# Gate/up banks and row scaling in the merged stage and the expert loop of a fused attention and mixture-of-experts kernel

## What was changed

In slots 0 to 5 the units use two pairs of banks in turn, so that a unit's gate and up products wait for the reads of the unit before the last one. The sum of two gate weights is made at the end of slot 0 and no longer as VectorE's first step. In the expert loop VectorE does all 8 row products; the squares of blocks 5 and 11 of every chunk go to ScalarE. From the ninth chunk on, scores have two more pairs of buffers, in rows that are dead by then.

```diff
--- before.py
+++ after.py
@@ -1303,7 +1303,10 @@
-        scb = [x2TR[:, FIRST_SHARED:FIRST_SHARED + HALF, :], shared_w[:, 0:HALF * W].rearrange("p (e w) -> p e w", e=HALF)]
+        scores_first = [x2TR[:, FIRST_SHARED:FIRST_SHARED + HALF, :], shared_w[:, 0:HALF * W].rearrange("p (e w) -> p e w", e=HALF)]
+        SPARE = CHUNKS // 2
+        scores_late = [[dead_rows[:, (2 * b + h) * HALF * W:(2 * b + h + 1) * HALF * W].rearrange("p (e w) -> p e w", e=HALF)
+                        for h in range(2)] for b in range(2)]
...
+        EARLY_UNITS = PER_SLOT * ARGUED
...
+        BY_ACT = (KE // 2 - 1, KE - 1)
+
+        def scores_of(e, h):
+            return scores_first[h] if e < SPARE else scores_late[e % 2][h]
...
+        def gate_up_banks(m):
+
+            other = m % 2 == 1 and m < EARLY_UNITS
+            return (bank_s if other else [gate_one, up_one]), (m - 1 if m <= EARLY_UNITS else m)
...
+                    elif e < SPARE:
+                        sp.wait_ge(s_scaled, NE * (e - 1) + HALF * h + HALF)
+                    elif e < SPARE + 2:
+                        sp.wait_ge(s_C, 2 * CHUNKS)
+                        sp.wait_ge(s_U, 2 * CHUNKS)
                     else:
-                        sp.wait_ge((s_near, s_far)[h], HALF * e)
+                        sp.wait_ge(s_scaled, NE * (e - 2) + HALF * h + HALF)
...
-                last_experts_scaled(0)
                 for s in range(EXPERT, N_SLOTS):
-                    e = s - EXPERT
...
-                    if some(e + 1):
-                        last_experts_scaled(e + 1)
...
+                def squared_by_act(e, k):
+                    act.wait_ge(s_relu, KA * e + ORDER.index(k) + 1)
+                    nc.scalar.activation(hid[(KE * e + k) % (LAG + 1)], relu[k % LAG], ACT.Square).then_inc(s_asq, 1)
...
-                v.wait_ge(d_w, 16 * 8)
-                nc.vector.tensor_tensor(wg_k[:], wg_k[:], wg_v[:], ALU.add).then_inc(s_wsum, 1)
...
-                def first_expert_scaled(e, k):
-
+                def rows_scaled(e, k):
+
+                    h = k // HALF
                     if k == 0:
                         v.wait_ge(d_row[e % 3], 16 * (e // 3) + 16)
-                        v.wait_ge(d_sc[0], 16 * e + 16)
-                    nc.vector.tensor_tensor(xsc[e % 2][:, k, :], scb[0][:, k, :], xeb[e % 3], ALU.mult).then_inc(s_near, 1)
+                    if k % HALF == 0:
+                        v.wait_ge(d_sc[e % 2][h], 16 * (e // 2) + 16)
+                    nc.vector.tensor_tensor(xsc[e % 2][:, k, :], scores_of(e, h)[:, k % HALF, :], xeb[e % 3],
+                                            ALU.mult).then_inc(s_scaled, 1)
...
                     shared_added(down_unit(s, 2))
+                    if s == 0:
+                        v.wait_ge(d_w, 16 * 8)
+                        nc.vector.tensor_tensor(wg_k[:], wg_k[:], wg_v[:], ALU.add).then_inc(s_wsum, 1)
...
-                        if SPREAD <= at < SPREAD + HALF and some(e + 1):
-                            first_expert_scaled(e + 1, at - SPREAD)
+                        if SPREAD <= at < SPREAD + NE and some(e + 1):
+                            rows_scaled(e + 1, at - SPREAD)
...
-                    wait(pe, s_hm, m)
-                    nc.tensor.matmul(gate_one[:], sg[:, j * P:(j + 1) * P], xT, start=True, stop=True).then_inc(s_gate, 1)
-                    wait(pe, s_hid, m)
-                    nc.tensor.matmul(up_one[:], su[:, j * P:(j + 1) * P], xT, start=True, stop=True).then_inc(s_up, 1)
+                    (gate_bank, up_bank), read = gate_up_banks(m)
+                    wait(pe, s_hm, read)
+                    nc.tensor.matmul(gate_bank[:], sg[:, j * P:(j + 1) * P], xT, start=True, stop=True).then_inc(s_gate, 1)
+                    wait(pe, s_hid, read)
+                    nc.tensor.matmul(up_bank[:], su[:, j * P:(j + 1) * P], xT, start=True, stop=True).then_inc(s_up, 1)
```

More of the change, by code:

```diff
@@ L1344, in program @@
         s_eup = sem("e_up_multiplied"); s_relu = sem("e_relu"); s_esq = sem("e_squared"); s_ssq = sem("e_shared_squared")
-        s_near = sem("e_first_experts_scaled"); s_far = sem("e_last_experts_scaled")
+        s_scaled = sem("e_rows_scaled"); s_asq = sem("e_squared_by_act")
         s_eout = sem("e_down_multiplied"); s_y = sem("e_out_ready"); d_y = [sem(f"e_stored{b}") for b in range(2)]
-        d_row = [sem(f"e_rows_loaded{k}") for k in range(3)]; d_sc = [sem(f"e_scores_loaded{h}") for h in range(2)]
+        d_row = [sem(f"e_rows_loaded{k}") for k in range(3)]; d_sc = [[sem(f"e_scores_loaded{b}{h}") for h in range(2)] for b in range(2)]
         s_estage = sem("l_expert_weights_staged")
@@ L1367, in hid_bank, with by_vector @@
             return ring[n % len(ring)], n + 1 - back
+        BY_ACT = (KE // 2 - 1, KE - 1)
+        def scores_of(e, h):
+            return scores_first[h] if e < SPARE else scores_late[e % 2][h]
+        def by_vector(e, k):
+            return (KE - len(BY_ACT)) * e + k + 1 - sum(a <= k for a in BY_ACT)
         def sum_bank(e):
@@ L1506, in load_rows @@
                         sp.wait_ge(s_eup, KA * (e - 2))
-                        sp.wait_ge(s_near, HALF * (e - 2))
-                        sp.wait_ge(s_far, HALF * (e - 2))
+                        sp.wait_ge(s_scaled, NE * (e - 2))
                     sp.wait_ge(d_xst[e % 2], 16 * (e // 2) + 16)
@@ L1515, in load_scores @@
                         sp.wait_ge(s_ecast, 2)
+                    elif e < SPARE:
[3 more added lines that the diff above has]
+                        sp.wait_ge(s_U, 2 * CHUNKS)
                     else:
-                        sp.wait_ge((s_near, s_far)[h], HALF * e)
+                        sp.wait_ge(s_scaled, NE * (e - 2) + HALF * h + HALF)
                     sp.wait_ge(d_scst, 16 * RC * (e // RC) + 16 * RC)
                     source = scores_d[e, HALF * h:HALF * h + HALF].rearrange("e t n -> (e t n)")
-                    sp.dma_start(scb[h], source.rearrange("(o e w) -> o e w", o=1, e=HALF).to_broadcast([P, HALF, W])).then_inc(d_sc[h], 16)
+                    sp.dma_start(scores_of(e, h), source.rearrange("(o e w) -> o e w", o=1, e=HALF).to_broadcast([P, HALF, W])).then_inc(d_sc[e % 2][h], 16)
                 def store_out(e):
@@ L1693, in expert_weights_cast @@
                     nc.gpsimd.tensor_copy((up_w, dn_w)[which][:], staged).then_inc(s_ecast, 1)
[L1695 to L1702, removed]
                 def expert_constants():
@@ L1753, in gate_tanh @@
                     wait(act, s_hm, m)
-                    nc.scalar.activation(th[:], gate_one[:], ACT.Tanh, scale=0.5).then_inc(s_th, 1)
+                    nc.scalar.activation(th[:], gate_up_banks(m)[0][0][:], ACT.Tanh, scale=0.5).then_inc(s_th, 1)
                 def ctx_out(c):
@@ L1849, in relu_out @@
                     if k < KE:
-                        wait(act, s_esq, KE * e + k + 1 - LAG)
+                        if k >= LAG or e > 0:
+                            before, of = (k - LAG) % KE, e - (k < LAG)
+                            if before in BY_ACT:
+                                act.wait_ge(s_asq, len(BY_ACT) * of + BY_ACT.index(before) + 1)
+                            else:
+                                act.wait_ge(s_esq, by_vector(of, before))
                         nc.scalar.activation(relu[k % LAG], hid_bank(n)[0], ACT.Relu).then_inc(s_relu, 1)
@@ L1899, in _ @@
                         relu_out(s - EXPERT, at)
+                        if at > 0 and ORDER[at - 1] in BY_ACT:
+                            squared_by_act(s - EXPERT, ORDER[at - 1])
+                        if at == KA - 1 and ORDER[at] in BY_ACT:
+                            squared_by_act(s - EXPERT, ORDER[at])
                         if at in (0, 4, 6, 10) and some(new):
@@ L1933, in gated_up @@
                     wait(v, s_hid, m)
-                    nc.vector.scalar_tensor_tensor(hm[:], th[:], 1.0, gate_one[:], ALU.add, ALU.mult).then_inc(s_hm, 1)
+                    nc.vector.scalar_tensor_tensor(hm[:], th[:], 1.0, gate_up_banks(m)[0][0][:], ALU.add, ALU.mult).then_inc(s_hm, 1)
                     v.wait_ge(s_hm, m + 1)
                     v.wait_ge(s_up, m + 1)
-                    nc.vector.tensor_tensor(hidden[m % 2][:], up_one[:], hm[:], ALU.mult).then_inc(s_hid, 1)
+                    nc.vector.tensor_tensor(hidden[m % 2][:], gate_up_banks(m)[0][1][:], hm[:], ALU.mult).then_inc(s_hid, 1)
                 def shared_added(m):
@@ L2091, in routing @@
                     nc.vector.tensor_tensor(scores[:], scores[:], ehit[:], ALU.mult).then_inc(s_scored, 1)
-                def first_expert_scaled(e, k):
+                def rows_scaled(e, k):
+                    h = k // HALF
                     if k == 0:
                         v.wait_ge(d_row[e % 3], 16 * (e // 3) + 16)
-                        v.wait_ge(d_sc[0], 16 * e + 16)
-                    nc.vector.tensor_tensor(xsc[e % 2][:, k, :], scb[0][:, k, :], xeb[e % 3], ALU.mult).then_inc(s_near, 1)
```

(17 more changed lines are left out.)

## The program it belongs to

```python
# end of the first layer, for the last 6 of 16 chunks: shared part of the first expert block
shared = silu(x @ sg) * (x @ su) @ sd                 # sg, su: 128 x 1024, sd: 1024 x 128
# second layer: gates of the mLSTM attention, with x = [q, k, v], here k = v = ctx
ig, fg = x @ igate_kernel + igate_bias, x @ fgate_kernel + fgate_bias
...
# then the last expert block: 8192 rows, 8 experts, top 2, 176 hidden
routed_in = xf[token_ids] * scores_sorted[:, None]
h = square(relu(routed_in.astype(bf16) @ w_up[seg].T))    # per expert
routed_out = h @ w_down[seg].T
out = combined.sum(axis=1) + square(relu(xf @ shared_w_up.T)) @ shared_w_down.T
```

## Where the time went without the edit

| what | value |
|---|---|
| time, median of 3 runs | 1638.95 us (1635.85 to 1646.46) |
| profiled execution | 1638.61 us, span 1636.9 us |
| TensorE matmul, busy in the span | 1439.0 us (88%) |
| VectorE | 947.2 us (58%) |
| ScalarE | 749.5 us (46%) |
| GpSimd | 728.5 us (45%) |
| GpSimd's row products (L1702): idle before them until the scores' DMA | 55.6 us, 6 times |
| first matmul of the last phase, of the expert loop's `sup` products (L2305) | 974.4 us, 1328.1 us |

### Profiler output for the unedited kernel

One profiled execution on the slowest core, in us unless ns is written; L12 is line 12 of the kernel. 1 busy time (PEld: TensorE's weight loads), 2 busy tenths in 40 slices (PEclk: granted clock), 3 DMA queues, 4 the chain that ended last, 5 costly groups with the idle time before them and its releaser, 6 DMA issues. The chain is left out here.

```text
span 1636.9 us, 32042 instructions
## 1 busy us (share of the span) xinstructions
PE 1439.0 (88%) x11918; PEld 965.7 (59%) x11918; DVE 947.2 (58%) x2467; ACT 749.5 (46%) x1991; POOL 728.5 (45%) x842
## 2 busy tenths in 40 slices
PE   5989999999987999999999967699989777978677
PEld 3545555555544666659889854466666555645444
DVE  4677777777664522223323323446756588797887
ACT  4756766766743322222222213334444354545454
POOL 2143444344323277763444444224655464764332
PEclk9999999999987999999999988989988777887889
DMA  4200100010003410101222212243434452444342
GB/s 148 88 27 21 34 27 26 29 34 21 8 8 141 154 50 14 51 16 44 84 85 65 67 36 93 65 145 115 131 98 135 136 177 99 163 136 150 137 186 78
DMA packets 120346, 135.96 MB, mean 83 GB/s; under 512 B 22216, under 2 KB 90996, under 8 KB 116096
## 3 DMA queue, kind: packets, MB, share of 16 engines
q1 hardware_dynamic: 113536, 123.31, 23.4%
q0 software_dynamic: 6656, 10.61, 2.1%
HBM read 91.73 MB, written 45.30 MB: 84 GB/s over the span
## 5 line engine op out<-in xcount | busy, mean ns | idle before, releaser
L745 PE MATMUL quad<-whhT,hT 128*128 128x384 f32 x384 | 156.9, 534 | 0.0
L915 POOL DMA_INDIRECT dispatched<-x2R,scatterR x128 | 124.8, 975 | 42.7 <-issue 41.0
L1671 POOL TENSOR_TENSOR fac<-ms,minus_half 128x32 f32<-128x32 f32 x16 | 88.1, 5504 | 118.1 <-DVE ms L2033 118.1
L1143 POOL DMA_INDIRECT choice_out<-eout,home x80 | 80.6, 1007 | 131.6 <-DVE eout L1185 116.5
L1025 DVE TENSOR_TENSOR hidden<-quad,silu 128x512 f32<-128x512 f32 x80 | 55.3, 691 | 134.6 <-ACT silu L929 134.3
L298 POOL TENSOR_SCALAR rs<-sq_sum 128x4 f32<-128x4 f32 x48 | 12.6, 263 | 251.1 <-ACT squares L393 251.1
L1194 DVE TENSOR_TENSOR ehid<-quad,esilu 128x512 f32<-128x512 f32 x80 | 55.3, 691 | 119.3 <-ACT esilu L1167 119.3
L1167 ACT ACTIVATE esilu<-quad 128x512 f32<-128x512 f32 x80 | 47.8, 597 | 162.6 <-PE quad L1219 162.6
L929 ACT ACTIVATE silu<-quad 128x512 f32<-128x512 f32 x80 | 47.8, 597 | 162.0 <-PE quad L1068 162.0
L1057 PEld LDWEIGHTS pair_s<-shared_w,hidden 128*128 128x128 f32 x640 | 84.0, 192 | 38.5 <-issue 36.1
L1851 ACT ACTIVATE ct<-quad 128x512 bf16<-128x512 f32 x132 | 76.0, 596 | 45.6 <-PE quad L2311 25.7
(11 more groups left out here) (357 smaller groups left out, 3687.8 us busy)
## 6 DMA issues: line engine op xcount, KB each, us to landing
x2TR<-scores_by_expert SPq DMA_DIRECT2D x16, 1024.0 KB, 4.7
shared_w<-scores_by_expert SPq DMA_DIRECT2D x16, 1024.0 KB, 7.1
choice_out<-clear SPq DMA_DIRECT2D x16, 512.0 KB, 8.1
both<-choice_out SPq DMA_DIRECT2D x16, 512.0 KB, 3.8
dispatched<-x2TR SPq DMA_DIRECT2D x13, 400.0 KB, 4.7
xg<-dispatched SPq DMA_DIRECT2D x40, 130.0 KB, 2.2
pin<-in_ctx_dram SPq DMA_DIRECT2D x64, 64.0 KB, 2.4
xin<-in_x_dram SPq DMA_DIRECT2D x16, 256.0 KB, 2.8
```

Source lines behind the costliest of these rows:

```text
L745: nc.tensor.matmul(gates[:, j, P:4 * P], turned[:, j * P:(j + 1) * P], whhT[:], start=False, stop=False, skip_group_check=True)
L915: nc.gpsimd.indirect_dma_start(out=dispatched, out_offset=bass.IndirectOffsetOnAxis(ap=scatterR[:, k, t:t + 1], axis=0), in_=x2R[:, t, :], ...
L1143: nc.gpsimd.indirect_dma_start(out=choice_out, out_offset=bass.IndirectOffsetOnAxis(ap=home[r % GROUPS][:, t:t + 1], axis=0), in_=eout[r % ...
L1671: nc.gpsimd.tensor_tensor(fac[:].rearrange("p (j h) -> p j h", h=NH), ms[:].rearrange("p (j h) -> p j h", h=NH), minus_half[:, 0:NH].unsqu ...
```

## A guess before measuring

The prediction took VectorE to set the expert loop's end, with TensorE close behind. It added about 45 us there (3 us by 16 chunks) and 6 us in slots 0 to 5, about 50 us in all: 1590 us, range 1562 to 1624.

## On the chip

The kernel now needs 3.0% less time.

The kernel after takes 1591.08 us (median of 4 runs, 1588.74 to 1594.60) against 1641.03 us for the kernel before on the same chip: a ratio of 0.9697, 95% interval 0.9659 to 0.9735, about 50 us less. The profiled execution took 1590.5 us.

A forecast was written before the change was run, and what follows sets the result against it.

The forecast's parts named there:

- The sum: Whole kernel: about 45 us from the expert loop and 6 us from slots 0 to 5, about 50 us won.
- added work: Expert loop, VectorE: four more row products (2.7 us) less two squares (0.8 us), 1.9 us more a chunk.
- The merged stage: Slots 0 to 5: products run ahead into waits, but the step order remains; about 1 us a slot, 6 us won.
- The slowing: Expert loop: beside GpSimd's 5.57 us of products some four VectorE operations lose about 1.07 us each; 4.3 us a chunk won.
- The waits for scores: Expert loop: GpSimd's waits for the scores' DMA, holding back up products and head factor, mostly go; 1 us a chunk.
- The net: Expert loop: slowing and waits won, less VectorE's added work, give 3 us by 16 chunks, about 45 us.

## Review

### Why the prediction was right, and where its terms were off

The forecast was 1590 us, faster; the kernel took 1591.08 us. The main cause was named rightly: GpSimd's elementwise products on SBUF tiles held VectorE up, and taking them away was worth more than the products cost VectorE. This is shown by one run: with four such products a chunk put back on GpSimd, for nobody's use, and all else as in the kernel after, the time went from 1591.08 to 1642.05 us. That the forecast came within 2 us of the measured time is luck in part, since its terms were off in both directions.

The Trainium skill, "SBUF — State Buffer", section "SBUF: two separate sides", says that GpSimd and VectorE share a pair of SBUF ports under an exclusive lock, and that of a VectorE operation with two SBUF inputs and a GpSimd operation that reads SBUF the one that starts first blocks the other for its whole length. The traces agree for the products: 0.68 us became 1.75 us, and 61 VectorE operations ran over 0.1 us longer in the expert loop of the kernel before than in the kernel after, beside 64 GpSimd products.

**The sum.** As they stand, the terms for a chunk (4.3 us of slowing and 1 us of waits won, 1.9 us of added work lost) give 3.4 us, 54 us by 16 chunks, and with the merged stage's 6 us 60 us. The forecast took 3 us a chunk, which by 16 is 48 us, and wrote about 45. So its 50 us lie below its own terms.

**The merged stage: 6 us forecast.** Right in kind, a little low. The forecast was that products run ahead into waits and that about 1 us a slot is won. A slot went from 13.99 to 12.56 us, 1.43 us, and slots 0 to 5 took 7.5 us less in the trace. With this part alone the kernel took 1629.04 us beside 1637.90.

**The slowing: 4.3 us a chunk forecast.** The mechanism was right and the term too large. It took four slowed operations of 1.07 us in every chunk; the rows that it read show two (1.75 and 1.48 us) beside one set of GpSimd's four products, and only some later chunks show four. For the loop as a whole, the groups of VectorE's operations in the kernel before show this (line, operation, tiles, count | busy us, mean ns | idle before):

```profile
L2104 DVE TENSOR_TENSOR qn<-ct 128x512 bf16<-128x512 bf16 x96 | 49.7, 531 | 6.5 <-ACT ct L1851 4.4
L2104 DVE TENSOR_TENSOR ct<-ct 128x512 bf16<-128x512 bf16 x48 | 25.6, 534 | 20.0 <-ACT ct L1851 19.7
L2106 DVE TENSOR_TENSOR srelu<-srelu 128x512 f32<-128x512 f32 x32 | 25.4, 794 | 23.4 <-ACT srelu L1854 23.1
L2098 DVE TENSOR_TENSOR late<-x2TR 128x512 bf16<-128x512 f32 x20 | 24.1, 1215 | 0.0
L2098 DVE TENSOR_TENSOR both<-x2TR 128x512 bf16<-128x512 f32 x24 | 22.8, 951 | 0.0
L2104 DVE TENSOR_TENSOR ckT<-ct 128x512 bf16<-128x512 bf16 x48 | 22.4, 466 | 2.1 <-ACT ct L1851 0.6
...
L2098 DVE TENSOR_TENSOR late<-x2TR,xeb_third 128x512 bf16<-128x512 f32 x12 | 11.4, 949 | 0.0
...
L2098 DVE TENSOR_TENSOR both<-x2TR,xeb_third 128x512 bf16<-128x512 f32 x8 | 6.5, 815 | 0.0
```

and in the kernel after:

```profile
L2129 DVE TENSOR_TENSOR qn<-ct 128x512 bf16<-128x512 bf16 x80 | 32.9, 420 | 3.1 <-ACT ct L1865 1.5
L2131 DVE TENSOR_TENSOR srelu<-srelu 128x512 f32<-128x512 f32 x32 | 22.0, 687 | 28.1 <-ACT srelu L1868 28.1
...
L2120 DVE TENSOR_TENSOR both<-x2R,x2TR 128x512 bf16<-128x512 f32 x24 | 16.3, 688 | 0.0
```

At the means of after, the kernel before's 192 squares would take 80.6 us and not 97.7, its 64 row products 44.0 and not 64.8, its 32 shared squares 22.0 and not 25.4. That is 41.3 us. Steps of the routing and the attention were held too: 31 operations of 128x128 on two tiles took 18.9 us and take 9.3 us, and three casts of 128x128 took 2.7 us and take 0.7 us. In all about 53 us, 3.3 us a chunk.

**The waits for scores: 1 us a chunk forecast.** Too large as well. More score buffers alone, with the products left on GpSimd, won 3.7 us in the whole time (interval 0.3 to 9 us) and 9.1 us of the loop in one trace. With one pair of buffers in the kernel after, the loop was as long as with all of them (258.39 and 258.50 us).

**The net: 3 us in each of 16 chunks, 45 us.** The loop won 33.8 us in the trace, 3.2 before the first output and 30.6 after it, and not evenly: the first five periods nothing, the last ten 3.1 us each. The step that failed is the one that counted VectorE's time as the end of every chunk. In the first five periods VectorE's busy time fell from 104.01 to 94.41 us, and these 9.6 us shortened nothing. In the kernel before, TensorE has 67.5 us of that stretch on the chain of work that ended last (followed back from the last instruction, at each step to what it had waited for), VectorE 45.5 us, and of the 17.7 us by which VectorE's operations ran longer than in the kernel after, about 9 us lie on the chain. In the kernel after, the chain has 68.7 us of VectorE there, 17.5 us of them row products, and 40.6 us of TensorE. So the four added products most likely took what the slowing gave back; this is read from one trace of each kernel, and no run tried it.

In the last ten periods VectorE's operations ran 28.2 us longer than in the kernel after, and 25.6 us of that lie on the chain, as in this piece of a late chunk:

```profile
1577.99 1.71 DVE both L2098
1579.70 1.40 DVE qn L2104
1581.11 1.67 DVE both L2098
1582.78 1.68 DVE srelu L2106
1584.46 0.04 issue
1584.50 2.07 PE quad L2331 x8
```

So time given back to VectorE counted there. The same piece of the chain in the kernel after:

```profile
1539.32 0.60 DVE late L2120
1539.92 0.61 DVE srelu L2131
1540.53 0.04 issue
1540.58 1.16 PE bank_t L2359 x8
```

It also shows a gain that the forecast had left out. The eight down products behind the shared square took 2.07 us here in the kernel before and 1.16 us in the kernel after; over the twenty such groups of the last ten periods the means are 1.39 and 1.17 us. TensorE was idle 36.3 us of these periods in the kernel before and 16.8 us in the kernel after, and its granted clock was 0.85 and then 0.94 (with GpSimd's products put back, 0.89); for the same products it was busy 123.18 and then 111.37 us. Of the 31.3 us won there VectorE's own busy time accounts for 15.8 us (124.61 to 108.86); the rest is time in which VectorE waited for the others, TensorE's slower products among them. How it divides between the clock and the order of the waits was not tried.

**Why the total still fit.** The loop's gain fell 11 us short of the 45. 6.8 us of the 48.1 lie in stretches that the change doesn't touch: 2.6 us ahead of the last phase, and 4.2 us in the later slots of the merged stage. Those later slots took 214 to 221 us in seven traces, and went with the granted clock of TensorE there: 214.11 and 214.28 us at 0.94, 217.11 at 0.92, 216.74 at 0.91, and 217.96, 218.29 and 221.43 at 0.90; at 0.90 stood the kernel before and also one with the whole change in it. These 6.8 us made up for most of what was missing, and the forecast had no term for them: this part of the fit is luck. What raises the clock there in some executions is not settled.

### What to carry to other kernels

Where GpSimd and VectorE both multiply pairs of SBUF tiles, price the pair and not each alone: here GpSimd's 5.57 us for four products cost VectorE up to 4.3 us, 3.3 us in the mean, while the same four products on VectorE take 2.7 us. A row in which one form of an operation shows two durations (0.68 and 1.75 us) is the sign to look at what the other engine does at that moment. And read from the chain which engine ends each part of a loop before a saving is multiplied by all its rounds: here 1.9 us of VectorE's time a chunk was worth nothing in five chunks, and 1.6 us came with 3.1 us in each of ten.

### What the runs showed of the hardware

Not every GpSimd operation holds VectorE up. The head factor (a power, 128x32, from SBUF) runs 5.56 us, and VectorE's products beside it in the kernel after keep their time:

```profile
1400.23 5.56 POOL L1693 TENSOR_TENSOR fac<-ms,minus_half 128x32 f32<-128x32 f32 x1 [14.37 <-DVE ms L2053]
...
1400.39 0.74 DVE L2120 TENSOR_TENSOR late<-shared_w,x2TR 128x512 bf16<-128x512 f32 x1
...
1401.05 0.68 DVE L2131 TENSOR_TENSOR srelu<-srelu 128x512 f32<-128x512 f32 x1
```

By the page of the Trainium skill, "SBUF — State Buffer", section "SBUF: two separate sides", a GpSimd operation that reads SBUF would hold the lock for its whole length. This trace differs: 0.74 and 0.68 us beside a step of 5.56 us.

Nor is every VectorE operation held. In the routing steps of the kernel before, beside GpSimd's products (1465.12 to 1470.19), an operation with two SBUF inputs took 1.24 us (0.29 in the kernel after), and a reduction with one took its usual 0.28 us:

```profile
1466.56 1.24 DVE L2085 TENSOR_TENSOR ehit<-ehit,erank 128x128 f32<-128x128 f32 x1
1467.83 0.28 DVE L2086 TENSOR_REDUCE erk<-ehit 128x16 f32<-128x128 f32 x1
```

One input alone does not free an operation, though. A cast of 128x128 from float32 to bf16 took 1.29 us beside GpSimd's products (1328.15 to 1333.80), and a later one of the same shape 0.23 us once they were done:

```profile
1330.10 1.29 DVE L1994 CAST m_parts_sb<-mrow 128x128 bf16<-128x128 f32 x1
...
1334.25 0.23 DVE L2002 CAST m_parts_sb<-m_left 128x128 bf16<-128x128 f32 x1
```
